# Self-attention: the rounding factor of a head formed by GpSimd in front of the rounding, not by VectorE

### What is the reference?

```python
def _fq(x, delta, zp, n_bits):
    xi = _round_ste(x / delta) + zp
    xq = jnp.clip(xi, 0.0, 2.0 ** n_bits - 1.0)
    return (xq - zp) * delta

def _attn(x, ctx, wq, wk, wv, wo, bo, dq, dk, dv, dw):
    ...
    sim = jnp.einsum('bhid,bhjd->bhij', _fq(q, dq, 128.0, 8), _fq(k, dk, 128.0, 8)) * SCALE
    attn = jax.nn.softmax(sim, axis=-1)
    out = jnp.einsum('bhij,bhjd->bhid', _fq(attn, dw, 0.0, 8), _fq(v, dv, 128.0, 8))
    ...
x = _attn(h1, h1, a1_wq, a1_wk, a1_wv, a1_wo, a1_bo, d_q1, d_k1, d_v1, d_w1) + x
```

### What does the change do?

The factor of item k is issued by GpSimd directly in front of the rounding of item k; it waits for the reciprocal, and the rounding waits for it. VectorE's product and its wait for the rounding of item k - 4 are gone.

```diff
+            def sa_factor(k):
+                i = k % SAB
+                pool.wait_ge(signal("sa_rec"), k + 1)
+                g.tensor_tensor(rfac[:, i:i + 1], rrec[:, i:i + 1], inv[:, 3:4], ALU.mult).then_inc(signal("sa_fac"), 1)
+
             def sa_round(k):
                 i = k % SAB
                 pool.wait_ge(signal("sa_fac"), k + 1)
...
             for k in range(T * H):
+                sa_factor(k)
                 sa_round(k)
                 if k % H == 4:
                     sa_bias(k // H)
...
-            def sa_factor(k):
-                i = k % SAB
-                dve.wait_ge(signal("sa_rec"), k + 1)
-                if k >= SAB:
-                    dve.wait_ge(signal("sa_rn"), k - SAB + 1)
-                v.tensor_tensor(rfac[:, i:i + 1], rrec[:, i:i + 1], inv[:, 3:4], ALU.mult).then_inc(signal("sa_fac"), 1)
-
...
                 if LAG <= k < T * H + LAG:
                     sa_evacuate(k - LAG)
-                if 1 <= k <= T * H:
-                    sa_factor(k - 1)
```

### What does the profiler show before the change?

The page is one execution under the profiler, slowest core; times in us unless marked ns, Lnnn a source line. Parts: engine busy times, 40 slices in busy tenths (PEclk is TensorE's granted clock), DMA queues, the critical chain, the costliest instruction groups (busy, mean ns, idle before and its releaser), DMA issues.

```text
span 1296.3 us, 22503 instructions
## 1 busy us (share of the span) xinstructions
PE 1068.0 (82%) x8007; PEld 614.8 (47%) x8007; DVE 892.5 (69%) x1679; ACT 753.3 (58%) x1432; POOL 551.6 (43%) x508
## 2 busy tenths in 40 slices
PE   4898858899899987778888777787874766899998
PEld 3677746677566653222232222222222444465565
DVE  2887856888212255999999999999993899512211
ACT  3665636666422245988888888888883565312110
POOL 3445445674100001666666666666664674200000
PEclk8899989999999998555555555555555587799999
DMA  5610001010000010888888777888874000000000
GB/s 163 166 34 7 6 20 50 34 34 2 1 1 1 0 65 17 152 142 143 144 141 149 138 140 142 143 146 144 143 143 65 1 1 1 1 3 14 16 17 16
DMA packets 298985, 88.95 MB, mean 69 GB/s; under 512 B 283068, under 2 KB 297342, under 8 KB 298622
## 3 DMA queue, kind: packets, MB, share of 16 engines
q1 hardware_dynamic: 298877, 87.58, 35.2%
HBM read 15.68 MB, written 4.19 MB: 15 GB/s over the span
## 4 chain that ended last, share of the span: by engine, by line
PE 44%; DVE 23%; ACT 18%; issue 10%; POOL 3%; SPq 2%; DVEq 1%; DMA 0%; POOLq 0%; ACTq 0%
ACT hT L1016 11%; DVE nmx L1299 9%; PE MP L696 9%; PE SP L818 8%; PE SP L717 4%; ACT nms L1012 4%; PE MP L641 4%; PE MP L585 4%; DVE sm L1157 3%; DVE mx L1141 3%; PE TP L621 2%; PE SP L745 2%; PE MP L791 2%; PE MP L655 2%; PE SP L602 2%
## 5 line engine op out<-in xcount | busy, mean ns | idle before, releaser
L462 POOL TENSOR_SCALAR E<-hT,rfac 128x1024 f16<-128x1024 f32 x256 | 286.5, 1119 | 226.0 <-DVE rfac L1312 225.6
L777 PEld LDWEIGHTS MP<-V,ET 128*128 128x128 bf16 x2048 | 77.2, 106 | 307.1 <-DVE ET L1318 288.9
L1299 DVE TENSOR_REDUCE nmx<-SP 128x1 f32<-128x1024 f32 x171 | 208.0, 1217 | 8.3 <-PE SP L767 7.3
L1016 ACT ACTIVATE hT<-SP,nms,sim_scale 128x1024 f32<-128x1024 f32 x171 | 205.8, 1203 | 5.7
L777 PE MATMUL MP<-V,ET 128*128 128x16 bf16 x2048 | 98.2, 177 | 99.6 <-DVE ET L1318 99.6
L1141 DVE TENSOR_REDUCE mx<-SP 128x16 f32<-128x1232 f32 x64 | 91.6, 1432 | 78.1 <-PE SP L602 49.2
L1318 DVE TENSOR_SCALAR ET<-A 128x1024 bf16<-128x1024 f16 x256 | 114.4, 447 | 3.1 <-DMA A<-E 2.4
L818 PE MATMUL SP<-XT,big 128*128 128x512 f32 x256 | 110.6, 592 | 1.5 <-ACT XT L887 1.5
L387 POOL TENSOR_TENSOR E<-E,rec 128x1232 f32<-128x1232 f32 x32 | 72.0, 2249 | 85.3 <-DVE rec L1162 68.1
L1012 ACT ACTIVATE nms<-nmx,sim_scale 128x1 f32<-128x1 f32 x256 | 75.3, 294 | 55.5 <-DVE nmx L1299 55.1
L1299 DVE TENSOR_REDUCE nmx<-TP 128x1 f32<-128x1024 f32 x85 | 103.4, 1217 | 3.8 <-PE TP L767 3.7
(11 more groups left out here) (204 smaller groups left out, 2018.1 us busy)
## 6 DMA issues: line engine op xcount, KB each, us to landing
A<-E SPq DMA_TRANSPOSE x256, 3.1
X<-in_x SPq DMA_DIRECT2D x4, 512.0 KB, 7.9
big<-in_L_xattn_W SPq DMA_DIRECT2D x2, 1024.0 KB, 10.7
scratch<-AT SPq DMA_DIRECT2D x4, 512.0 KB, 3.2
A<-scratch SPq DMA_DIRECT2D x2, 1024.0 KB, 5.4
big<-in_L_xattn_ff_w SPq DMA_DIRECT2D x1, 2048.0 KB, 8.9
out<-X SPq DMA_DIRECT2D x4, 512.0 KB, 2.9
w_L_xattn_ff_w<-in_L_xattn_ff_w SPq DMA_DIRECT2D x1, 1024.0 KB, 9.4
```

The lines of the kernel that those rows point to most:

```text
L462: g.tensor_scalar(RN[:, i, :], EX[:, i, :], rfac[:, i:i + 1], HROUND, ALU.mult, ALU.add).then_inc(signal("sa_rn"), 1)
L777: mm = pe.matmul(MP[:, t % 2, h * HD:(h + 1) * HD], PT[:, k % 2, c * P:(c + 1) * P], V1[:, t // TB * TB + c, h * HD:(h + 1) * HD], start=c ...
L1016: s.activation(EX[:, i, :], SC[k % len(SC)].rearrange("p a n -> p (a n)"), ACT.Exp, bias=nms[:, i:i + 1], scale=sim_scale[:, 0:1], accum_o ...
L1299: v.tensor_reduce(nmx[:, i:i + 1], SC[k % len(SC)].rearrange("p a n -> p (a n)"), AX, ALU.max, negate=True).then_inc(signal("sa_max"), 1)
```

### How fast was the old version?

| what | value |
|---|---|
| time, median of 3 | 1298.19 us (1294.72 to 1298.54) |
| the profiled execution's own time / its span | 1298.03 us / 1296.3 us |
| stretch from the first factor to the last | 513 to 983 us |
| busy in that stretch, of 470.0 us | VectorE 444.2, ScalarE 408.9, GpSimd 297.1, TensorE 372.6 us |
| granted TensorE clock in it | 0.50 |
| DMA share in it | 0.82, 143 GB/s |
| exponential / its accumulator read / scaling of the maximum, ScalarE | 1.20 / 0.19 / 0.29 us |

### Faster or slower?

The edit saved 0.71% of the run time.

The changed kernel takes 1288.98 us (median of 5, 1287.62 to 1291.60), the kernel before 1298.54 us beside it (median of 5): ratio 0.9929, 95% interval 0.9908 to 0.9951, 6 to 12 us less. The profiled execution took 1288.98 us, its span is 1287.3 us (1296.3 before).

The account below looks back on a forecast made before the run. The prediction took the 470 us self-attention stage to be paced by a two-head turn of VectorE closing over ScalarE: 3.40 to 3.33 us over about 112 undisturbed pairs, 8 us less; likeliest 1291 us, range 1279 to 1313.

Parts of the forecast that it names:

- The chain of two heads: Self-attention stage: VectorE's turn closes over ScalarE's scaling and exponential, the factor on it once in two heads; 3.40 becomes 3.33 us.
- The size, 0.07 us: VectorE in self-attention: the factor holds the maximum back by 0.07 us only (704.52 to 704.59), as VectorE overlaps neighbours.
- The count, 112 pairs and 8 us: Self-attention stage: 3.40 to 3.33 us over about 112 undisturbed pairs saves 8 us; heads beside the output projection gain nothing.
- GpSimd's side: GpSimd before each rounding: about 0.7 us idle takes the factor, estimated 0.2 us, and 0.1 us until the rounding sees it.
- The way to the other side: Factor and hand-over cost 0.2 us more: rounding, factor, evacuation in series need about 1.75 us a head, about 1311 us.
- The danger: GpSimd and VectorE exclude each other on some operations; the factor may wait for the evacuation's end, 0.34 us after its start.

### Why was the prediction right?

The forecast was 1291 us, 0.6% faster; measured were 1288.98 us and a ratio of 0.9929 (0.9908 to 0.9951).

The main cause: VectorE has one instruction less between the evacuation (it turns a head's transposed probabilities into bfloat16 for TensorE) and the next head's maximum. With it gone the maximum starts 0.34 us after the evacuation, in place of 0.41. Put back there alone, with the result unused and everything else as in the changed kernel, it brings the time to 1295.66 us, 0.9993 of the kernel before (0.9984 to 1.0003). A reciprocal of one input in the same place does the same (0.9999).

- **The chain of two heads.** The forecast was that the maximum releases ScalarE's scaling and exponential, whose end releases the reciprocal two heads on, and that the product lies on this chain once in two heads. Right: two heads took 3.40 us and take 3.33 us. That ScalarE's part lies on the chain was shown by leaving the scaling of the maximum out: the changed kernel fell to 1270.24 us and the kernel before to 1275.64 us.
- **The size, 0.07 us and not the 0.15 us in the product's row.** Right. Neighbouring instructions of VectorE overlap in the trace: in the kernel before the maximum starts 0.07 us after the product, 0.08 us before the product's row ends. Start to start is what a slot costs.
- **Why 17.1 us less of VectorE's busy time gave 8.0 us in the stage.** VectorE's slot went from every head, but one of two was waiting for ScalarE anyway: of the two heads of a pair the short one went from 1.62 to 1.55 us (medians of the tiles), the long one stayed at 1.78 to 1.79. There the gap became idle time: the reciprocal waited for the exponential 4 times, 3.4 us in all, before, and 92 times, 17.5 us, after.
- **The count, 112 pairs and 8 us.** Right: a tile of 16 heads went from 29.56 to 29.10 us, 7.4 us in 16 tiles. Turn by turn that is six pairs and the turn at the bias addition (2.18 to 2.11 us), each 0.07 us shorter: seven a tile, 112 in all. The two heads beside the output projection gained nothing together, as forecast: one went from 2.38 to 2.31 us, the other from 2.83 to 2.91. What is left to the 9.6 us between the medians lies within the interval, which begins at 6 us.
- **GpSimd's side.** The forecast gave GpSimd about 0.7 us of idle time before each rounding; it was 0.68 and 0.48 us by turns, and with the factor 0.27 us and, in the short turn, only the 0.08 us that one of its instructions follows on another. Forecast was that its factor might wait for the evacuation and that the rounding would start 0.56 us after the evacuation's start, in place of 0.59; it starts 0.57 us after. The product takes 184 ns alone (0.2 us was the estimate) and 0.24 to 0.31 us beside an evacuation, and ends 0.04 to 0.05 us after it. With no factor on any engine the kernel took 1287.14 us (0.9925), so the factor on GpSimd costs next to nothing.
- **The way to the other side.** The danger was real, its price too high and its place another. The forecast was that 0.2 us more on GpSimd would put rounding, factor and evacuation of every head in series, 1.75 us a head and about 1311 us. The factor formed twice, 0.19 us more, gave 1298.41 us, the whole gain back. But the series held in four of a tile's 16 turns only, at 1.68 us, for an evacuation that the rounding held up ended 0.28 us after it and not its own 0.42 us later; that is next to no loss against 1.67 us. Of the 0.46 us that a tile lost, 0.29 lie in three turns at the bias addition and 0.13 in one ahead of the output projection, which the forecast didn't have.

Of the exclusion the Trainium skill says, in "SBUF — State Buffer", section "Who interferes with whom", that a VectorE instruction in a two-port mode contends with GpSimd, and one with two SBUF inputs with a GpSimd instruction that reads SBUF; that the pair of ports they share is an exclusive lock, so that one blocks the other; and that one with at most one SBUF input outside those modes doesn't contend. The trace agrees at the bias addition: beside it the product of two inputs took 0.68 us in three tiles of the kernel before, against 0.15 us elsewhere; a reciprocal of one input in that place took 0.15 us; the evacuation took 0.98 us beside the bias addition and, with ScalarE's scaling left out, 1.10 us beside a rounding, against 0.42. Beside GpSimd's own factor, which reads SBUF too, the product put back on VectorE took 0.15 us, no longer than elsewhere: no contention is shown there.

One reading misleads. In the changed kernel the chain of waits gives GpSimd 30% of the span. It gives it 30% too in the kernel with VectorE's product put back, which is as slow as the kernel before, and 2% without a factor, which changes no time. The chain in the stage of the changed kernel shows why:

```profile
698.98 0.25 POOL rfac L460
699.23 0.09 issue
699.32 1.12 POOL E L467
700.44 0.22 issue
700.66 0.02 POOLq L466
700.68 0.03 issue
700.70 0.32 POOL rfac L460
```

Between 700.44 and 700.70 us GpSimd stood idle: its factor waited for the reciprocal that ended at 700.62 us, but the walk put these 0.27 us down to issue and GpSimd's own queue, and stayed on GpSimd. An engine that is idle once in each pair of heads isn't what sets the pair's time.

Without ScalarE's scaling the two kernels differ on undisturbed heads by 0.06 us on every head (1.54 against 1.60 us), not on every second one, but by 5.4 us in all. The turns of the two traces show the rest: of about 0.75 us that a tile gains it loses 0.10 at the bias addition (2.23 against 2.13 us) and 0.25 in two turns at the output projection (1.77 against 1.64 and 3.15 against 3.03 us), where VectorE waits for TensorE, in the longer one 0.36 us against 0.18 for the projection's result. What stays open is whether VectorE sets the 1.54 us or GpSimd, which has no idle time left in these heads.

### What carries over to other kernels?

Price an instruction that leaves a loop by start to start of its neighbours, not by its row, and count it only where the loop's chain passes it: a loop over two engines can pass it once in two turns and turn the other saving into waiting. Before work goes to an idle engine, look whether the two engines exclude each other, and whether its idle time holds the moved work with the wait that this adds, in the disturbed turns too: here the factor waited for the evacuation and cost nothing, and 0.19 us more took the whole gain back. Where a chain of waits has moved to another engine, look for that engine's idle time in each pass of the loop, and take the suspected work away, before believing that the limit has moved.

### What did the runs show of the hardware?

The exclusion between GpSimd and the evacuation holds for GpSimd's rounding, too, which has one tensor input: without ScalarE's scaling, one head behind a bias addition, the evacuation that met the rounding took 1.10 us in place of 0.42 us and ended 0.27 us after the rounding. Here the blocked one didn't begin anew when the other ended: the small product on GpSimd ends 0.04 us after the evacuation, though it takes 0.18 us alone. And an evacuation that started 0.15 us before a rounding's end took 0.42 us, no longer than others. GpSimd's rounding itself became longer, 1225 ns on average in place of 1122, in the kernel without a factor, where it starts beside the evacuation.
